# Unit maps computed inside the sort's steps, small tables ahead of the fills, and earlier loads in a graph network kernel

### Which function is being tuned?

```python
gate = silu(edge_attr @ F1W + F1b) @ F2W + F2b + (emb[z[src]] * (emb[z[dst]] @ adapt)).sum(-1, keepdims=True)
msg  = gate * h[dst] * (cw * mult[dst])[:, None]            # summed over src, then layer norm
for i in range(4):
    Q, K  = ln(h @ Wq[i]), ln(h @ Wk[i])
    score = (Q[src] * K[dst]).sum(-1) + 0.1 * (edge_attr * Q[src][:, :40]).sum(-1) + log(max(mult, 1))[dst]
    smax  = segment_max(score, src)
    es    = exp(minimum(score - smax[src], 20.0))
    aggi  = segment_sum(es / segment_sum(es, src)[src] * (h[dst] @ Wm[i]), src)
    z     = concat([h, aggi]) @ Wu[i]
    h     = ln(h + leaky(z))
out = x + h, then one convolution over dst with degree norms
```

### Which lines change?

Six things: (1) the embedding table's transposes, product and store come ahead of the fills, on ScalarE and in the sync queue; (2) the unit maps leave the setup, and half a pass (two of four quarters, for one of the two maps) is done at the end of each of 200 sort steps, with the transposes behind the sort; (3) in the second gather stage a group's stores come seven steps after its load, not four; (4) in the layers the own rows and transposed one-hots are loaded when the maxima were gathered, the other one-hots in a load of their own with its own semaphore, and sums are stored two pairs later; (5) the exponentials of the running maxima's drops move from a GpSimd subtraction into two ScalarE exponentials; (6) ScalarE's middle parts come earlier in its step.

```diff
@@ setup
+                sp.wait_ge(setup_s, 2)
+                sp.dma_start(emb2_d, emb_sb[:, :]).then_inc(emb_out, 16)
+
                 sp.wait_ge(fills, 1)
...
-                sp.wait_ge(setup_s, 2)
-                sp.dma_start(emb2_d, emb_sb[:, :]).then_inc(emb_out, 16)
...
             def _(act):
-                act.wait_ge(fills, 1)
-                fill_records(act, NG // 2, NG)
                 act.wait_ge(setup_p, 1)
                 act.activation(embT[:, :], p_x[0:EMB, 0:NELEM], ACT.Copy).then_inc(setup_s, 1)
                 act.wait_ge(setup_p, 2)
                 act.activation(emb_sb[:, EMB:2 * EMB], p_x[0:NELEM, 256:256 + EMB], ACT.Copy).then_inc(setup_s, 1)
+                act.wait_ge(fills, 1)
+                fill_records(act, NG // 2, NG)
...
-                for t in range(TW):
-                    for k in range(2):
-                        for q in range(J):
-                            at = q * 2 * TW + t
-                            v.tensor_scalar(jump[:, k, q, :], place_of[:, q, :], tab_g[k][:, at:at + 1],
-                                            tab_g[k][:, at + TW:at + TW + 1], ALU.is_ge, ALU.mult)
-                    v.drain()
-                    for k in range(2):
-                        v.tensor_tensor(moved[k], moved[k], jump[:, k], ALU.add)
-                    v.drain()
@@ sort, VectorE
-                run_steps(v, body, STEPS)
+                def jumps(t, k, half):
+
+                    for q in range(2):
+                        at = (2 * half + q) * 2 * TW
+                        v.tensor_scalar(jump[:, q, :], place_of[:, 2 * half + q, :], tab_g[k][:, ds(t + at, 1)],
+                                        tab_g[k][:, ds(t + (at + TW), 1)], ALU.is_ge, ALU.mult)
+                    v.drain()
+                    to = moved[k][:, 2 * half:2 * half + 2, :]
+                    v.tensor_tensor(to, to, jump, ALU.add)
+                    v.drain()
+
+                turns = (TW - 1) // 2
...
+                with v.Fori(0, turns) as r:
+                    for u in range(U):
+                        body(r * U + (U + u), u)
+                        jumps(r * 2 + u // 4, u // 2 % 2, u % 2)
+                with v.Fori(U + turns * U, main - U + 1, U) as i:
+                    for u in range(U):
+                        body(i + u, u)
...
@@ second gather stage, sync queue
-                    if at_least(i, 4):
-                        store(i - 4, (u - 4) % U)
+                    if at_least(i, U - 1):
+                        store(i - U + 1, (u + 1) % U)
@@ layers, sync queue
                     def load(i, u):
                         if at_least(i, R):
-                            sp.wait_ge(l_agg, i + base - R + 1)
+                            sp.wait_ge(l_mg, i + base - R + 1)
...
+                    def load_hots(i, u):
+                        if at_least(i, R):
+                            sp.wait_ge(l_agg, i + base - R + 1)
+                            sp.sem_inc(held, 1)
                         sp.dma_start(pair_oh[u].rearrange("p (a n) -> p a n", a=G),
-                                     yoh_d[ds(i * G, G), :, :].rearrange("a p n -> p a n")).then_inc(y_in[u], 16)
+                                     yoh_d[ds(i * G, G), :, :].rearrange("a p n -> p a n")).then_inc(y_hot[u], 16)
...
                         load(i, u)
-                        if at_least(i, R):
-                            store(i - R, u)
+                        if at_least(i, 1):
+                            load_hots(i - 1, (u - 1) % R)
+                        if at_least(i, R + 2):
+                            store(i - R - 2, (u - 2) % R)
@@ layers, GpSimd
-                        pool.tensor_tensor(arg[u][0:NP, GJ:GJ + G], drop[s][:, :], peaks[0:NP, ds(i * G + 1, G)], ALU.subtract)
@@ layers, ScalarE
-                        act.activation(es[u][:, :], arg[u][:, :], ACT.Exp).then_inc(l_es, 1)
+                        for g in range(G):
+                            act.activation(es[u][0:NP, GJ + g:GJ + g + 1], peaks[0:NP, ds(i * G + (1 + g), 1)], ACT.Exp,
+                                           bias=drop[u % 2][:, g:g + 1], scale=-1.0)
+                        act.activation(es[u][:, 0:GJ], arg[u][:, 0:GJ], ACT.Exp).then_inc(l_es, 1)
...
                             high(i - 2, b)
+                            middle(i - 2, b)
                         if three_:
                             highs(i - 3, c)
-                        if two:
-                            middle(i - 2, b)
                         if now:
-                            mask(i, u, range(0, J))
+                            mask(i, u, range(0, 2))
                         if three_:
                             middles(i - 3, c)
                         if now:
-                            mask(i, u, range(J, GJ))
+                            mask(i, u, range(2, GJ))
@@ layers, TensorE
-                        pe.wait_ge(y_in[u], KEYED[u] + after_pair(64, l, i))
+                        pe.wait_ge(y_in[u], KEYED[u] + after_pair(48, l, i))
```

More of the change, by code:

```diff
@@ L105, in round, with run_pairs @@
         return self.turn + self.at // R
-def run_pairs(eng, body):
+def run_pairs(eng, body, first=1):
     rounds = (PAIRS - 1) // R
-    for i in range(R):
-        body(Pair(0, i), i)
-    with eng.Fori(1, rounds) as t:
+    for i in range(first * R):
+        body(Pair(0, i), i % R)
+    with eng.Fori(first, rounds) as t:
         for u in range(R):
@@ L327, in build @@
                   for c in range(S)]
-        place_of = work[0:TG, 0:EG].rearrange("p (q n) -> p q n", q=J)
-        moved = [work[0:TG, (1 + k) * EG:(2 + k) * EG].rearrange("p (q n) -> p q n", q=J) for k in range(2)]
-        jump = rec_t[0:TG, 0:2 * EG].rearrange("p (k q n) -> p k q n", k=2, q=J)
+        at_row = KR * EG
+        place_of = row_out_t[0:TG, at_row:at_row + EG].rearrange("p (q n) -> p q n", q=J)
+        moved = [row_out_t[0:TG, at_row + (1 + k) * EG:at_row + (2 + k) * EG].rearrange("p (q n) -> p q n", q=J)
+                 for k in range(2)]
+        jump = row_out_t[0:TG, at_row + 3 * EG:at_row + 3 * EG + 2 * P].rearrange("p (q n) -> p q n", q=2)
         gsel = [rec_t[0:NB, (2 + k) * EG:(2 + k) * EG + NG] for k in range(2)]
@@ L333, in build @@
         flat_g = agg_in_t[:, :, :].rearrange("p a b -> p (a b)")
-        tab_g = [flat_o[0:TG, k * EG:k * EG + J * 2 * TW] for k in range(2)]
+        tab_g = [row_out_t[0:TG, NB * KW - (k + 1) * J * 2 * TW:NB * KW - k * J * 2 * TW] for k in range(2)]
         keyT_s = oh_t[:, :].bitcast(F32)
@@ L508, in _ @@
                           allow_small_or_imprecise_dtypes=True).then_inc(consts, 1)
-                pool.iota(place_of, pattern=[[TG * P, J], [1, P]], base=0, channel_multiplier=P,
-                          allow_small_or_imprecise_dtypes=True).then_inc(consts, 1)
-                pool.wait_ge(consts, 9)
+                pool.wait_ge(consts, 8)
                 pool.affine_select(out=ident[:, :], in_=ident[:, :], compare_op=ALU.not_equal, fill=1.0,
@@ L528, in _ @@
             def _(pe):
-                pe.wait_ge(consts, 11)
+                pe.wait_ge(consts, 10)
                 pe.wait_ge(loaded, 16 * LOADS)
@@ L572, in _ @@
                 mm.then_inc(setup_p, 1)
-                pe.wait_ge(base_v, 6)
-                for k in range(2):
-                    for q in range(J):
-                        mm = pe.transpose(p_mT[k][:, q * TG:(q + 1) * TG], moved[k][:, q, :], ident[0:TG, 0:TG])
-                mm.then_inc(setup_p, 1)
             @block.scalar
             def _(act):
-                act.wait_ge(fills, 1)
-                fill_records(act, NG // 2, NG)
                 act.wait_ge(setup_p, 1)
@@ L619, in _ @@
                 for s in range(R):
-                    v.memset(arg[s][:, :], 0.0)
+                    v.memset(es[s][:, :], 1.0)
                 v.memset(acc_t[:, :], 0.0)
                 v.memset(blk_row[:, 0:1], -1.0)
-                v.wait_ge(consts, 11)
+                v.wait_ge(consts, 10)
                 v.tensor_copy(identb[:, :], ident[:, :])
@@ L712, in _ @@
                     v.memset(tabs[k][:, TW + NB:2 * TW], FAR if k else 0.0)
-                    v.tensor_copy(moved[k], place_of)
                     v.drain()
-                v.drain().then_inc(base_v, 1)
-                v.wait_ge(setup_p, 10)
-                for k in range(2):
-                    v.tensor_copy(tab_g[k], p_t[k][0:TG, 0:J * 2 * TW])
-                v.drain()
-                for t in range(TW):
-                    for k in range(2):
-                        for q in range(J):
-                            at = q * 2 * TW + t
-                            v.tensor_scalar(jump[:, k, q, :], place_of[:, q, :], tab_g[k][:, at:at + 1],
-                                            tab_g[k][:, at + TW:at + TW + 1], ALU.is_ge, ALU.mult)
-                    v.drain()
-                    for k in range(2):
```

(62 more changed lines are left out.)

### Where does the old version spend its time?

The page is one execution under the profiler, slowest core; times in us unless marked ns, Lnnn a source line. Parts: engine busy times, 40 slices in busy tenths (PEclk is TensorE's granted clock), DMA queues, the critical chain, the costliest instruction groups (busy, mean ns, idle before and its releaser), DMA issues. The chain is left out here.

```text
span 15404.6 us, 517229 instructions
## 1 busy us (share of the span) xinstructions
PE 9337.5 (61%) x128847; PEld 7756.7 (50%) x128847; DVE 9759.7 (63%) x34746; ACT 6233.6 (40%) x20389; POOL 8357.2 (54%) x11661
## 2 busy tenths in 40 slices
PE   2288887665666646666556566466665566664543
PEld 1155554555666645555545555455555455553333
DVE  5766666666666662488742788525886438884566
ACT  0133333333333322466622666324665226663321
POOL 2377777443222217666547566276664466663775
PEclk7555555555555557655567555575555665555555
DMA  7244444998666649988779888599886898884976
GB/s 238 56 118 118 118 118 111 300 298 228 190 190 190 190 115 365 312 238 233 211 218 371 234 239 232 133 371 297 238 239 184 261 355 235 235 235 122 255 163 111
DMA packets 3504824, 3336.37 MB, mean 217 GB/s; under 512 B 1395956, under 2 KB 3019872, under 8 KB 3504340
## 3 DMA queue, kind: packets, MB, share of 16 engines
q1 hardware_dynamic: 2452813, 1800.50, 41.0%
q0 software_dynamic: 344288, 824.24, 20.2%
q10 hardware_dynamic: 707488, 708.92, 13.4%
HBM read 2288.89 MB, written 1043.04 MB: 216 GB/s over the span
## 5 line engine op out<-in xcount | busy, mean ns | idle before, releaser
L1699 POOL DMA_INDIRECT own<-far_d,idx x1824 | 1724.3, 945 | 1482.9 <-issue 1064.7
L1065 POOL DMA_INDIRECT rec_d<-rec,idx x1564 | 1554.4, 994 | 708.4 <-issue 476.7
L1971 ACT ACTIVATE meta<-big_a,score 128x128 f32<-128x128 bf16 x4864 | 1543.8, 388 | 229.1 <-DVE score L1803 227.8
L1733 POOL DMA_INDIRECT tab<-xrow_d,idx x1216 | 1173.5, 965 | 506.9 <-issue 402.8
L2065 PE MATMUL p_mT<-ident,meta 128*128 128x128 f32 x1824 | 623.6, 445 | 1106.7 <-DVE meta L1813 1106.7
L1337 POOL DMA_INDIRECT tab<-xrow_d,idx x456 | 432.0, 947 | 1478.6 <-DVE idx L1392 1425.4
L1479 PE MATMUL p_agg<-work,meta 128*128 128x49 f32 x3648 | 872.4, 414 | 588.0 <-DVE acc L1381 437.5
L1095 PE MATMUL p_t<-own,hots 125*128 125x98 bf16 x10944 | 843.3, 248 | 559.5 <-DMA own<-far_d,idx 217.8
L1479 PEld LDWEIGHTS p_agg<-work,meta 128*128 128x128 f32 x3648 | 812.0, 328 | 623.9 <-issue 623.9
L1095 PEld LDWEIGHTS p_t<-own,hots 125*128 125x128 bf16 x10944 | 723.3, 121 | 667.0 <-issue 659.9
L1083 DVE TENSOR_SCALAR hots<-row_iota,rec 128x128 bf16<-128x128 bf16 x3648 | 683.3, 262 | 510.2 <-DMA own<-ei_d 484.6
(11 more groups left out here) (366 smaller groups left out, 27885.1 us busy)
## 6 DMA issues: line engine op xcount, KB each, us to landing
xrow_d<-tab ACTq DMA_DIRECT2D x1824, 196.0 KB
big_a<-yoh_d SPq DMA_DIRECT2D x608, 512.0 KB
hots<-xohT_d SPq DMA_DIRECT2D x1824, 128.0 KB
hots<-yohT_d SPq DMA_DIRECT2D x608, 256.0 KB
hots<-yoh_d SPq DMA_DIRECT2D x304, 512.0 KB
rec<-xea_d SPq DMA_DIRECT2D x1824, 80.0 KB
row_out<-keyT_d SPq DMA_DIRECT2D x391, 256.0 KB
rec<-rec_d SPq DMA_DIRECT2D x456, 182.0 KB
```

What stands on the lines that cost most here:

```text
L1065: pool.indirect_dma_start(out=rec_d[:, :], out_offset=bass.IndirectOffsetOnAxis(ap=idx[u][0:w, j:j + 1], axis=0), in_=rec_w[u][0:w, j, :], ...
L1699: pool.indirect_dma_start(out=own[u][:, :], out_offset=None, in_=far_rows, in_offset=bass.IndirectOffsetOnAxis(ap=idx[u][:, 2:3], axis=0)) ...
L1733: pool.indirect_dma_start(out=pair_f[u][:, g * J * KW:(g + 1) * J * KW], out_offset=None, in_=xrow_d[:, :], in_offset=bass.IndirectOffsetO ...
L1971: act.activation(masked[s][:, j, :], pair_hots[u][:, 1, j // J, j % J, :], ACT.Identity, bias=score[u][:, j:j + 1]).then_inc(l_mask, 1)
```

### How fast was the old version?

| | before |
|---|---|
| median of 3 runs (lowest to highest) | 15358.32 us (15350.19 to 15367.17) |
| profiled execution: its time, its span | 15406.5 us, 15404.6 us |
| PE / DVE / ACT / POOL busy, share of span | 61% / 63% / 40% / 54% |
| DMA share in the first 100 us, the next 100, the next 100 | 1.01, 1.04, 0.64 |
| unit maps, start of one pass to the next (419.32 to 422.90) | about 3.59 us |
| sort, 1000 to 1400 us: DVE / POOL busy, POOL issues | 273.02 / 306.24 us, 308 |
| second gather stage, 4200 to 4600 us: DVE busy, DMA share | 272.35 us, 0.66 |
| pairs of a layer, 6600 to 7000 us: DVE / ACT busy, DMA share | 326.98 / 273.40 us, 0.81 |

### Did it help?

The edit saved 0.72% of the run time.

The kernel after takes 15250.06 us (median of 4 runs, 15245.92 to 15252.81), the kernel before 15362.11 us in the 4 runs beside it. The ratio is 0.9928, 95% interval 0.9911 to 0.9945: faster by 0.7%, some 110 us, where 250 us were forecast.

The account below looks back on a forecast made before the run. Four stretches, each with its own limit, were added up: 15358 - 230 (setup) + 230 (sort) + 150 (second gather stage) - 400 (layers) = about 15110 us. Range 14850 to 15350 us; chance of faster 0.80.

Parts of the forecast that it names:

- Setup: Before the sort: 108.6 us wait behind fills and 183 us map loop go, block tables queue behind fills; counted 230 us less.
- Sort: Two hundred steps each get a half jump of about 1.1 us between targets and next one-hots, without slack; about +230 us.
- The rival: Sort, from a follow-up: GpSimd's four scatter issues hold it, maps mostly free; maps back gives 15400 us or more; no chance given.
- Second gather stage: A load waits for a store issued just before; queue turns in about 4.45 us against 4.12, 456 steps, +150 us.
- Layers: Queries no longer wait for one-hots, loads start a step earlier; 0.45 of 0.77 us a pair, 912 pairs, -400 us.
- The forecast's way to slower: Gather store lands after 3 us, stage turns in 5.1 us (+450), layers give 200 back: 15400 us; chance of slower 0.13.

### Why was the prediction half right?

The main cause of the outcome: early loads in the layers gained about 305 to 395 us and the setup 237 us, and two things the same change did gave 481 us of that back. A load in the second gather stage was made to wait for the landing of a store issued right in front of it (+198 us), and the unit maps were put on the one stretch of a sort step that has no slack (+284 us). Each was undone alone: with the layers' loads and stores put back the kernel took 15566.4 us, with the stores of the second gather stage four steps behind 15054.24 us, with the same map work moved a few instructions ahead 14994.4 us, against 15250.06 us. What failed in the prediction is the price of the two losses, 380 us forecast and 481 us measured. Beside it, the layers' gain was priced from one execution that lay 44 us above its kernel's median.

- **Setup: 230 us less were forecast, 236.6 us measured.** The forecast took the 108.6 us that VectorE stood for matmuls behind the fills, and the 51 passes of 3.59 us, 292 us together, and left some 60 us for block tables queued behind the fills. So it came: VectorE now waits 80.85 us for the block tables, against 5.94 us before. With the maps back in the setup its length grew by 187 us, so the early small tables are worth 50 us of those 108.6 us.
- **Sort: 230 us more were forecast, 283.7 us measured. The mechanism held, the size was short.** In each step VectorE picks from the positions that TensorE made, works out the targets and then the next one-hots, and TensorE needs these for the next positions: a ring of two engines. The added piece of the maps lies between targets and one-hots. It was estimated at 1.1 us from the old passes; in the step it is 1.34 us: 1.02 us of compares and add, 0.20 us idle ahead of the one-hots, and the gaps between. A piece is a quarter of a pass, so a pass of 3.59 us became four pieces of 1.34 us. The 16 us that 200 such pieces leave of the 284 us are in no single row. The rival was GpSimd, whose four scatters stood back to back before. But the step grew by all of the 1.34 us, TensorE's wait for the one-hots grew by the same, from 0.88 to 2.22 us, and GpSimd began to wait for the targets, so the ring had no slack to give. Moved into VectorE's 1.56 us wait for the positions, the same instructions left a step at 5.15 us, beside 5.14 us without them.
- **Second gather stage: 150 us more were forecast, 197.8 us measured. The mechanism held, the queue's turn was counted too short.** The slot's old one-hots must have landed before its next load may go. With eight slots and stores seven steps late, that store is the last but one thing issued, so every step pays the landing: from that store to the next load it is 2.79 to 3.70 us in four steps of the trace, and from a load to the next such store 1.16 to 1.35 us. The forecast had a turn of 4.45 us against 4.12 us; measured are 4.57 us against 4.14 us. Its 4.45 us are also not the sum of its terms: 1.5, 1.2 and a landing of 2.2 to 2.6 us make 4.9 to 5.3 us, so that it came this near is luck in part. The landing alone stands in no row, as the interval from store to load also holds the reading of a block number. The Trainium skill's page "DMA: Bandwidth & Descriptors", section "Anatomy of one DMA — SWDGE (gpsimd) path", puts a fixed cost of some 2.0 us on a DMA that GpSimd issues, and most of that on the receipt from the memory written, its last byte confirmed. The stores here are issued by the sync engine, and their intervals of 2.79 to 3.70 us leave room for a cost of that size, but no run here measures it alone. What the forecast did not see is how near the gain was: with stores six steps late, a whole step to land, the kernel took 14687.25 us and the stage's step 3.35 us, so the stage would have become 359 us shorter than before, not 198 us longer.
- **Layers: 400 us less were forecast, 395.2 us measured between the two traces; the size was luck in part.** The forecast named the queries' waits for late loads and priced them by VectorE's waits, 23.9 us for late maxima and 31.8 us for ScalarE's middle parts in 72 pairs, 0.77 us a pair, of which it took 0.45 us. The traces give 0.43 us a pair. But the larger of the two terms was worth nothing once the loads came early: with ScalarE's reordering and the drops' exponentials put back, the kernel took 15248.25 us. That part took VectorE's 0.44 us a pair at the middle parts away and put 0.72 us of ScalarE, standing for GpSimd, in their place; the forecast had this wait. What carried the gain is that TensorE's queries had waited, 33.1 us in 72 pairs, for loads of which the last, of 512 KB, holds nothing they use, and a pair earlier is enough for the rest. With the loads put back these waits came back, 28.0 us in 73 pairs.
- **The sum.** The forecast was 15110 us, 140 us below the 15250.06 us measured. Some 102 us of that are the two mis-sized terms (54 in the sort, 48 in the gather stage), 5 us the layers, less 7 us in the setup and 10 us between the stretches. The other 48 us are the difference between the traces and the medians: the rows came from a profiled execution that lay 44 us above its kernel's median. About 35 us of these can lie in the layers and the setup, so by the medians the layers gained some 360 to 395 us (estimates, from the same stages in other traces); the run with the loads put back gives 305 us for the loads alone. The forecast's way to slower, a store that lands only after 3 us and layers that give 200 us, does not add up either: 300 us more in the gather stage and 200 us less from the layers make about 15610 us, not 15400 us.

### What carries over to other kernels?

When stores are moved later in a ring of slots, count how many steps lie between a store and the load that needs it landed: one step too far turns a prefetch into a wait of a whole landing in every step (15250 us against 14687 us by one step). Work moved into a loop is free only inside a wait of the engine that takes it; follow the ring of waits between two engines and place it behind the last thing the other engine needs (14994 us against 15250 us with the same instructions). And where terms come from one profiled execution, set its time beside the median first: here it was 44 us longer, and not evenly, as the sort took 2031.0 us in it and 2031.8 us in another trace of the same code.

### What was not expected of the hardware?

The granted clock that the profile shows for TensorE in the sort differed between executions of the same sort, and the step did not follow it. The stretch from 1000 to 1400 us of the kernel after, and of the one with stores six steps late, whose sort is the same (columns: us, busy us of PE, PEld, DVE, ACT, POOL with counts, granted clock, DMA share, GB/s):

```profile
1000.00:1400.00 400.00, 259.57 (x1707) 164.14 (x1705) 281.07 (x1094) 114.60 (x427) 254.62 (x243) 1.00 0.37 93
```

```profile
1000.00:1400.00 400.00, 260.27 (x1708) 164.94 (x1708) 281.29 (x1095) 114.52 (x427) 254.56 (x244) 0.50 0.37 93
```

At a shown clock of 1.00 (2.4 GHz) and of 0.50 (1.2 GHz) the records have the same matmuls in the same busy time, and the whole sort took 2314.7 and 2314.0 us. In the kernel before, too, the four transposes of a step took 0.59 us at a shown 0.50, and 0.59 us after at a shown 1.00, though they lie on the loop that sets the step. The trace of the kernel after tells why: its records of the clock begin only at 2744.3 us, and a stretch without a record is shown as 1.00. Four transposes of the first gather stage, just ahead of the first record and just behind it, both at a shown 1.00:

```profile
2743.08 0.58 PE L1109 MATMUL p_t<-identb,hots 128*128 128x128 bf16 x4
2744.44 0.39 PE L1109 MATMUL p_t<-identb,hots 128*128 128x128 bf16 x4
```

From 2752 to 2760 us, at a recorded 0.50, the same four took 0.63 us. In the sort the starts of a step's four transposes lie 106 ns apart (median) in both kernels; in the gather stage they lie 106 ns apart at a recorded 0.50 and 55 ns at a recorded 1.00. So the sort ran at the lower level in both, and the 1.00 shown for it rests on no record. The Trainium skill's page "TensorE: Matmul & The Clock Gate", section "Seeing it yourself", warns that on this chip the trace's clock events have been seen to be unreliable; this trace, without an event in its first 2744 us, agrees with it.

Second, a DMA share of 0.61 in a stage that the queue paces says nothing of a limit of the transfers: with the stores one step earlier the same bytes a step went at a share of 0.87 and 235 GB/s, where the kernel after moved 171 GB/s.
